# A two-layer decoder: units of a mixture laid out by place and then expert, masks applied by VectorE alone, and the last mixture in parts with routing on centred rows

**Profiler page.** The page is one execution under the profiler, slowest core; times in us unless marked ns, Lnnn a source line. Parts: engine busy times, 40 slices in busy tenths (PEclk is TensorE's granted clock), DMA queues, the critical chain, the costliest instruction groups (busy, mean ns, idle before and its releaser), DMA issues.

```text
span 140.8 us, 2885 instructions; the slowest of 8 cores (139.2 to 140.8 us)
## 1 busy us (share of the span) xinstructions
PE 118.9 (84%) x1093; PEld 89.4 (64%) x1093; DVE 94.7 (67%) x317; ACT 75.6 (54%) x228; POOL 25.9 (18%) x44
## 2 busy tenths in 40 slices
PE   6599789998989998998958888987989797996960
PEld 2173568675765898987744243665877695994950
DVE  3655995599914639996989879972779975424312
ACT  3030885637956799844251317683499997202010
POOL 3308300110001100637544310001100002020101
PEclk9999999999999999999999999999999999999998
DMA  4999999940000000000000000000000000000000
GB/s 127 201 276 279 381 316 324 301 111 6 0 0 5 0 0 0 5 0 0 0 2 0 0 5 0 0 5 0 0 2 5 0 0 2 5 0 0 19 0 19
DMA packets 2845, 8.43 MB, mean 60 GB/s; under 512 B 320, under 2 KB 1584, under 8 KB 2480
## 3 DMA queue, kind: packets, MB, share of 16 engines
q1 hardware_dynamic: 2832, 8.26, 19.8%
HBM read 7.73 MB, written 0.13 MB: 56 GB/s over the span
## 4 chain that ended last, share of the span: by engine, by line
PE 41%; DVE 23%; ACT 20%; issue 9%; POOL 3%; DMA 2%; POOLq 0%; DVEq 0%; ACTq 0%
ACT big L437 6%; PE banks L984 5%; PE banks L974 4%; PE banks L1172 3%; PE banks L1199 3%; PE banks L1000 3%; PE banks L1136 2%; DMA first<-x_dram 2%; ACT big L402 2%; DVE big L643 2%; ACT big L409 2%; DVE top L642 2%; DVE junk L704 2%; POOL rstd L314 2%; PE banks L1036 2%
## 5 line engine op out<-in xcount | busy, mean ns | idle before, releaser
L314 POOL TENSOR_TENSOR rstd<-variance,powers 128x1 f32<-128x1 f32 x14 | 7.8, 557 | 84.8 <-DVE variance L600 83.5
L984 PE MATMUL banks<-first,big 128*128 128x128 f32 (+1 forms) x96 | 14.1, 279 | 2.7 <-ACT big L402 2.3
L409 ACT ACTIVATE big<-banks 128x512 f32<-128x512 f32 (+1 forms) x24 | 13.8, 603 | 2.9 <-PE banks L984 2.6
L984 PEld LDWEIGHTS banks<-first,big 128*128 128x128 f32 (+1 forms) x96 | 10.4, 140 | 7.1 <-ACT big L402 4.0
L642 DVE TENSOR_REDUCE top<-banks 128x4 f32<-128x512 f32 (+1 forms) x18 | 12.1, 672 | 1.7 <-PE banks L974 1.7
L643 DVE TENSOR_TENSOR big<-banks,top 128x512 f32<-128x512 f32 (+1 forms) x18 | 12.2, 680 | 0.6
L437 ACT ACTIVATE big<-banks,top 128x120 f32<-128x120 f32 x32 | 11.6, 474 | 0.0
L437 ACT ACTIVATION_READ_ACCUMULATOR big<-banks,top 128x1 f32 x32 | 9.6, 321 | 0.0
L379 ACT ACTIVATE xT<-banks 128x128 f32<-128x128 f32 x10 | 2.8, 277 | 12.2 <-PE banks L909 12.2
L915 PE MATMUL banks<-zeros 128*128 128x512 bf16 x26 | 7.7, 390 | 1.8 <-DVE small L775 1.6
L402 ACT ACTIVATE big<-banks,top 128x128 f32<-128x128 f32 (+1 forms) x24 | 6.8, 375 | 4.1 <-DVE top L640 4.1
(11 more groups left out here) (222 smaller groups left out, 278.7 us busy)
## 6 DMA issues: line engine op xcount, KB each, us to landing
weights<-weights_dram SPq DMA_DIRECT2D x1, 1801.0 KB, 13.5
weights<-weights_dram SPq DMA_DIRECT2D x1, 1410.0 KB, 22.3
weights<-weights_dram SPq DMA_DIRECT2D x2, 512.0 KB, 16.0
weights<-weights_dram SPq DMA_DIRECT2D x1, 768.0 KB, 10.5
const<-c_dram SPq DMA_DIRECT2D x1, 512.0 KB, 14.4
weights<-weights_dram SPq DMA_DIRECT2D x1, 449.5 KB, 6.6
row_parts<-dense_part_ SPq DMA_DIRECT2D x3, 128.2 KB, 17.4
weights<-weights_dram SPq DMA_DIRECT2D x1, 259.0 KB, 15.3
```

Source lines behind the costliest of these rows:

```text
L314: pool.tensor_tensor(rstd[s][:, :], var[s][:, :], minus_half, ALU.pow).then_inc(ev[f"rstd{k}"][s], 1)
L409: act.activation(probs[s][0:keys, 4 * T * g:4 * T * g + 4 * T], b[s][g][0:keys, :], ACT.Exp, scale=scale)\
L984: last = pe.transpose(b[s][g][0:keys, T * j:T * j + T], shifted[s][:, at:at + keys], ident)
```

**Starting point.**

| what | value |
|---|---|
| median of 3 runs | 142.93 us (142.25 to 142.95) |
| the profiled execution's own time | 142.59 us |
| its span, slowest of 8 cores | 140.8 us (cores 139.2 to 140.8) |
| TensorE matmul / VectorE / ScalarE / GpSimd busy | 84% / 67% / 54% / 18% of the span |
| granted TensorE clock | 0.994 to 0.996 |
| chain that ended last, by engine | TensorE 41%, VectorE 23%, ScalarE 20%, issue 9%, GpSimd 3%, DMA 2% |

**Computes.**

```python
def _L0_ffn_ref(x, gate_w, We1, be1, We3, be3, We2, be2, Ws1, bs1, Ws3, bs3, Ws2, bs2):
    ...
    scores = softmax(xt @ gate_w.T)              # 16 experts
    top_w, top_i = top_k(scores, 2)
    ...
    def _lmlp(x, W1, b1, W3, b3, W2, b2):
        a = silu(_llinear(x, W1, b1)[..., 1:])
        s = a * _llinear(x, W3, b3)[..., 1:]
        h = concatenate([_time(s), s])           # _time(s) = sqrt(sum(s * s) + 1)
        return _llinear(h, W2, b2)
    def _lresnet(x, y, w):
        z = x + w * y
        inner = -z[..., :1] ** 2 + sum(z[..., 1:] ** 2)
        return z / sqrt(clip(-inner, EPS))
    # y starts at the origin; the two chosen experts in order of index, then the shared one:
    #   y = _lresnet(y, _lmlp(xt, expert), weight)
    ...
def _L1_ffn_ref(hidden_states, W_router, W1, b1, Wo, bo, ln_gamma, ln_beta):
    logits = x @ W_router                        # 4 experts
    expert_idx = argmax(logits)
    h = gelu(einsum('th,ehi->tei', x, W1) + b1)
    intermediate = einsum('te,tei->ti', one_hot(expert_idx), h)
    return _layer_norm(intermediate @ Wo + bo + x, ln_gamma, ln_beta)
...
x = x + _L0_ffn_ref(_layernorm(x), ...)
...
x = x + _L1_ffn_ref(_layernorm(x), ...)
```

**Change tried.**

- First mixture: the columns of the weights are laid out by place and then expert, so that each partition p of a 128-column chunk belongs to expert p % 16. A mask of 16 experts repeated 8 times then serves for all chunks. Both masks are made that wide, turned (two TensorE transposes, one ScalarE copy), and VectorE multiplies the hidden units by each, with the mask read again for each of the 8 chunks. `spread`, `last_mask_out` and GpSimd's `keep_last` are gone. The sums of squares by expert use the same layout, and so 16 columns for each of 4 groups where there were 4.
- Last mixture: routing takes x minus its mean, turned and copied by its own two steps, ahead of the normed x. The masks of the four experts are spread with the untransposed mask as the weights and the identity as the moving operand. The hidden layer, GELU and the output product come in three parts, of 2, 1 and 1 chunks, in three banks.
- The constants `sel` and `sel4` and one transfer are gone, and `ORDER` is a new one for every engine. The counts in `KEEP_WARM` stay; its step ahead of `f.out` is gone.

```diff
-           ("ones", 128), ("pick", 8), ("sel4", NF * 128), ("sel", 16 * 128)]
+           ("ones", 128), ("pick", 8)]
...
-    "pool": "010101001001000110111101001101",
-    "act": "010011000000101110101100011011110000010011110110110001011001001101101010100100110010111001000001"
-           "10111110100100101011000101010110111011",
-    "dve": "010101000011110000011110100011110100011010011000111010100100011000101100111100110011101000111100"
-           "000000101011111110010001111010001111",
-    "pe": "001101000011110000001101010110001011010111011000001101101101010101010110010010011111001000110110"
-           "011000001001011110011100001010100111010110011010110100010010011100010101011011011111",
+    "pool": "0101010010000101111101001011",
+    "act": "010101000000011111001100011011110000010011110110110001001101010100111010010110010101110000000110"
+           "111110100100101011000101011011001010101111",
+    "dve": "010101000011110000011110100011110100011010001101010101011001000101001011001111001100111010001111"
+           "0000000010101111111010000011111100001111",
+    "pe": "001101000011110000001001110110001011010111011000001101101101010101010101010010111010001101010010"
+           "1001000011111101100000011010011101010110101101010001010001110000110010110011011100111111",
...
-                def keep_last():
-                    pool.wait_ge(ev["mask_last"][s], nth(n, "mask_last"))
-                    pool.wait_ge(ev["hidden"][s], nth(n, "hidden", 1))
-                    pool.tensor_tensor(kept[s][:, 1024:2048], hid[s], mask_last[s][:, :], ALU.mult)\
-                        .then_inc(ev["kept_last"][s], 1)
...
-                    act.activation(mT[s][:, :], b[s][0][:, 0:64].bitcast(BF16), ACT.Copy).then_inc(ev["maskT"][s], 1)
-
-                def last_mask_out():
-                    act.wait_ge(ev["spread"][s], nth(n, "spread", 0))
-                    act.activation(mask_last[s][:, :], banks[s][:, 0:1024], ACT.Copy).then_inc(ev["mask_last"][s], 1)
...
-                def gelu():
-                    act.wait_ge(ev["fh"][s], nth(n, "fh"))
-                    act.activation(fg[s], b[s][2], ACT.Gelu).then_inc(ev["fact"][s], 1)
+                def gelu(k):
+                    act.wait_ge(ev["fh"][s], nth(n, "fh", k))
+                    bank, first_, width = ((2, 0, 2), (3, 2, 1), (0, 3, 1))[k]
+                    act.activation(fg[s][:, 128 * first_:128 * (first_ + width)], b[s][bank][:, 0:128 * width], ACT.Gelu)\
+                        .then_inc(ev["fact"][s], 1)
...
+                def centre():
+                    dve.tensor_scalar(junk[s][:, :], res[s][:, :], mv[0][s][:, 0:1], None, ALU.subtract)\
+                        .then_inc(ev["centred"][s], 1)
...
-                    by_part = mk[s][:, :].rearrange("p (a c) -> p a c", a=4)
                     for j in range(2):
-                        ins = dve.tensor_scalar(by_part[:, 0:3, NE * j:NE * j + NE],
-                                                k32("iota").unsqueeze(1).to_broadcast([128, 3, NE]),
+                        ins = dve.tensor_scalar(mk_pair[s][:, 128 * j:128 * j + 128].rearrange("p (a c) -> p a c", a=8),
+                                                k32("iota").unsqueeze(1).to_broadcast([128, 8, NE]),
                                                 sm[s][:, 24 + j:25 + j], None, ALU.is_equal)
                     ins.then_inc(ev["masks"][s], 1)
...
                 def keep():
 
                     dve.wait_ge(ev["hidden"][s], nth(n, "hidden", 1))
-                    dve.wait_ge(ev["spread"][s], nth(n, "spread", 1))
-                    dve.tensor_tensor(kept[s][:, 0:1024], banks[s][:, 0:1024], hid[s], ALU.mult)\
+                    dve.wait_ge(ev["maskT"][s], nth(n, "maskT"))
+                    dve.tensor_tensor(kept[s][:, 0:1024].rearrange("p (c t) -> p c t", c=8),
+                                      hid[s].rearrange("p (c t) -> p c t", c=8),
+                                      mT_pair[s][:, 0:T].unsqueeze(1).to_broadcast([128, 8, T]), ALU.mult)\
                         .then_inc(ev["kept"][s], 1)
+
+                def keep_last():
+                    dve.tensor_tensor(kept[s][:, 1024:2048].rearrange("p (c t) -> p c t", c=8),
+                                      hid[s].rearrange("p (c t) -> p c t", c=8),
+                                      mT_pair[s][:, T:2 * T].unsqueeze(1).to_broadcast([128, 8, T]), ALU.mult)\
+                        .then_inc(ev["kept_last"][s], 1)
...
                     for j in range(2):
-                        dve.tensor_tensor_reduce(out=kept_norms[s][:, NE * j:NE * j + NE].rearrange("p (j m) -> p j m", j=4),
-                                                 in0=b[s][2][:, 0:128].rearrange("p (j x) -> p j x", j=4)[:, :, 0:4],
-                                                 in1=mk[s][:, NE * j:NE * j + NE].rearrange("p (j m) -> p j m", j=4),
+                        dve.tensor_tensor_reduce(out=kept_norms[s][:, 4 * NE * j:4 * NE * j + 4 * NE].rearrange("p (j m) -> p j m", j=4),
+                                                 in0=b[s][2][:, 0:128].rearrange("p (j x) -> p j x", j=4)[:, :, 0:NE],
+                                                 in1=mk_pair[s][:, 128 * j:128 * j + NE].unsqueeze(1).to_broadcast([128, 4, NE]),
                                                  scale=1.0, scalar=0.0,
...
+                def flip_centred():
+                    pe.wait_ge(ev["centred"][s], nth(n, "centred"))
+                    pe.transpose(b[s][1][:, 0:T], junk[s][:, :], ident).then_inc(ev["cflip"][s], 1)
...
-                    pe.transpose(b[s][0][:, 0:64].bitcast(BF16), mk[s][:, :], k16("ident")).then_inc(ev["mflip"][s], 1)
-
-                def spread(j):
-
-                    if j == 1:
-                        pe.wait_ge(ev["maskT"][s], nth(n, "maskT"))
-                    else:
-                        pe.wait_ge(ev["mask_last"][s], nth(n, "mask_last"))
-                    for c in range(8):
-                        last = pe.matmul(b[s][c // 4][:, 128 * (c % 4):128 * (c % 4) + 128],
-                                         k16("sel")[:, 128 * (8 * j + c):128 * (8 * j + c) + 128], mT[s][:, :],
-                                         start=True, stop=True)
-                    last.then_inc(ev["spread"][s], 1)
...
-                    pe.matmul(to, mT[s][:, :], row("e" + "AB"[j]), start=True, stop=False)
+                    pe.matmul(to, mT_pair[s][:, T * j:T * j + T], row("e"), start=True, stop=False)
...
-                    pe.wait_ge(ev["xT6"][s], nth(n, "xT6"))
-                    pe.matmul(b[s][1][:, 128:128 + NF], xT[s][:, :], w(5, "r"), start=True, stop=True)\
+                    pe.wait_ge(ev["centredT"][s], nth(n, "centredT"))
+                    pe.matmul(b[s][3][:, 0:NF], cT[s][:, :], w(5, "r"), start=True, stop=True)\
                         .then_inc(ev["flogits"][s], 1)
 
                 def flip_chosen():
...
                     pe.transpose(b[s][1][:, 256:320].bitcast(BF16), mk[s][:, :], k16("ident")).then_inc(ev["fflip"][s], 1)
 
                 def spread_chosen():
-                    pe.wait_ge(ev["fmT"][s], nth(n, "fmT"))
+                    pe.wait_ge(ev["fchosen"][s], nth(n, "fchosen"))
                     for e in range(NF):
-                        last = pe.matmul(b[s][0][:, T * e:T * e + T], k16("sel4")[:, 128 * e:128 * e + 128], mT[s][:, :],
+                        last = pe.matmul(b[s][0][:, T * e:T * e + T], mk[s][:, e:e + 1].to_broadcast([128, 128]), k16("ident"),
                                          start=True, stop=True)
                     last.then_inc(ev["fspread"][s], 1)
 
-                def expert_hidden():
-
-                    pe.wait_ge(ev["fT"][s], nth(n, "fT"))
-                    for c in range(4):
-                        to = b[s][2][:, 128 * c:128 * c + 128]
+                def expert_hidden(k):
+
+                    if k == 0:
+                        pe.wait_ge(ev["fT"][s], nth(n, "fT"))
+                        pe.wait_ge(ev["fmT"][s], nth(n, "fmT"))
+                    for c in ((0, 1), (2,), (3,))[k]:
+                        to = b[s][(2, 2, 3, 0)[c]][:, (0, 128, 0, 0)[c]:(128, 256, 128, 128)[c]]
                         for e in range(NF):
                             pe.matmul(to, w(5, "w1")[:, FI * e + 128 * c:FI * e + 128 * c + 128],
                                       fT[s][:, T * e:T * e + T], start=(e == 0), stop=False)
                         last = pe.matmul(to, row("f1")[:, 128 * c:128 * c + 128], mT[s][:, :], start=False, stop=True)
                     last.then_inc(ev["fh"][s], 1)
 
-                def expert_out():
-                    pe.wait_ge(ev["fact"][s], nth(n, "fact"))
-                    chunked_output(fg, 4, w(5, "o"), "fo", "fy")
+                def expert_out(k):
+                    if k == 0:
+                        pe.matmul(b[s][1][:, 384:512], k16("ones"), row("fo"), start=True, stop=False)
```

(64 more changed lines are left out.)

60 lines of the change are left out of this document (27 added, 33 removed).

**Forecast.** No engine alone was taken to bound the kernel; chains of short dependent steps end both mixtures. The terms summed as 142.9 - 1.5 - 1.6 - 1.1 = 138.7 us, range 136.6 to 140.9 us.

**After the run.**

| | before | after |
|---|---|---|
| median of 4 runs, us | 142.94 (142.25 to 142.99) | 138.84 (138.67 to 139.72) |
| span of the profiled execution, slowest core, us | 140.8 | 137.2 |
| granted TensorE clock, over the cores | 0.994 to 0.996 | 0.996 to 0.999 |
| TensorE / VectorE / ScalarE / GpSimd busy | 84 / 67 / 54 / 18% | 85 / 70 / 54 / 16% |

The account below looks back on a forecast made before the run.

Parts of the forecast that it names:

- First mixture: 1.5 us forecast: First mixture, length chain behind the first batch element's masking: 1.5 us credited for the new order without spreading of masks.
- the step behind it: First mixture: without spreading by TensorE and ScalarE, the first batch element's masking need not wait until 59.77 us.
- little comes from that: First mixture: moving GpSimd's masking to VectorE brings little, as VectorE is nearly full there.
- 2.4 us of added masking against 2.0 us of stall: First mixture: two maskings of about 1.21 us added to VectorE, against about 2.0 us that GpSimd held it up.
- Last mixture, start of the hidden layer: 1.6 us forecast: Last mixture, second batch element: centred routing, an earlier turn and directly spread masks start hidden work about 1.6 us earlier.
- GELU and the output product in parts: 1.1 us forecast: Last mixture, second batch element: only a quarter of GELU and output product stays exposed, saving about 1.1 us.
- The other side: Both mixtures: added maskings cost 2.4 us, the stall was slack, centring undoes the last mixture's gain; 143.8 us, slower 0.03.

**Why the prediction was right, and where a step of it was not.**

**The time, and its main cause.** 138.7 us was forecast, within 136.6 to 140.9 us, and 138.84 us was measured against 142.94 us before. The largest single cause is that TensorE no longer spreads masks in the first mixture: with 32 matmuls of that shape put back, whose results nobody reads, the kernel took 140.41 us, 1.6 us more (1.4 us of it between the masks and the result of that mixture). The last mixture gives about 2.3 us, out of several causes: with that stage alone put back the kernel took 141.15 us.

**First mixture: 1.5 us forecast, 1.6 us in the trace.** The size was near, the step behind it fell, and so the nearness is luck: the forecast only credited the 1.5 us, to masking that need not wait for the spread masks until 59.77 us. The cause is TensorE's time. With the unread matmuls masking still started at 55.94 us, and yet the stretch from the masks to the result took 26.71 us, as long as before (26.50 us), against 25.28 us in the changed kernel. TensorE had been busy for 9.82 of the 10.43 us behind the second element's masks, and now is for 8.33 of 9.31 us; the forecast had named only VectorE as nearly full there (9.18 of the same 10.43 us). The spreading stood ahead of matmuls that both elements needed. The other 0.4 us come ahead of these masks (25.68 us from the first self-attention's result, 26.07 us before). They stay with the unread matmuls in place, so spreading is not their cause; which part of the change is, was not tried.

**VectorE and GpSimd: "little comes from that" was right.** The forecast set 2.4 us of added masking against 2.0 us of stall. With that operation alone moved to VectorE the kernel took 143.17 us, 1.003 of before; with it alone back on GpSimd, 139.21 us, and the stretch from the masks to the result 0.5 us longer (25.81 us).

**Last mixture, start of the hidden layer: 1.6 us forecast, 1.8 us in the trace.** Right in size. The masks come 1.1 us sooner behind the wide attention's result (4.59 us against 5.72 us), and from the masks to the first hidden matmul it is 1.47 us against 2.14 us, 0.7 us for spreading without a turn and a copy; no run took that last part out. Of the 1.1 us, centring is 0.35 us: so much later the hidden layer started with routing on normed rows at the same place. The rest, about 0.8 us, is put down to the place of the turn in TensorE's order, and no run took out just that. With the turn put behind the whole hidden layer and half the output product, the hidden layer started 1.6 us later.

**What the forecast did not see: the clock.** Two variants lost more than their steps. With the turn put late the kernel took 141.62 us. The order cost 1.6 us on every core of the profiled execution (13.31 us from the wide attention's result to the last one, against 11.68 us). On the slowest core alone, after a stretch with TensorE busy for 0.88 us of 2, the granted clock also fell from 1.00 to 0.50, and the hidden matmuls took 1.6 us more (14.94 us in all). With routing on normed rows the kernel took 141.12 us. The later rows cost 0.8 us on the three cores whose clock held, of which 0.45 us where TensorE waits for the first element's rows (0.86 us). On the five other cores the clock then fell as well, on the slowest to 0.61 and 0.54 in two stretches of 2 us, and cost another 1.6 us. The pauses alone don't decide it: the other cores had the same ones and kept 1.00, and so did all cores of the kernel before, which routed on normed rows, with a stretch of 0.93 us busy of 2. What decides is open. What is shown is that the changed kernel kept its clock on all eight cores of its profiled execution, and that centring gives this order 0.8 us even where the clock holds.

**GELU and the output product in parts: 1.1 us forecast, 0.5 us in the trace.** This term was mis-sized. The forecast counted what is left behind the hidden layer, and that was right: from the last GELU's start to the residual it is 0.86 us against 1.90 us before. It left out that the output product of the first half then stands inside the hidden layer in TensorE's order, which takes 4.76 us from its first matmul to the last GELU instead of 4.26 us. With both put together again the stretch was 0.4 us longer, and the kernel's time, 138.99 us, can't be told from 138.84 us.

**The other side.** That the added maskings and the centring steps would cost more than they bring (143.8 us) did not come: both maskings end at 62.79 us, and VectorE then still waits 0.28 us for ScalarE. The maskings do reach the chain by another way: ScalarE had waited for GpSimd's power of three sums, which takes 1.77 us beside them and took 0.86 us before.

**What to carry to other kernels.**

On a nearly full in-order engine, ask of each step what stands behind it: 32 small matmuls whose results nobody waits for cost 1.6 us, and one turn moved behind the rest of another element's hidden layer cost 1.6 us. Splitting a tail into parts hides only what has a free engine; the work of the parts on the same engine stays in the sum. Where TensorE pauses of under a microsecond sit in front of long matmul stretches, look at the granted clock by stretches and on every core after every reordering: an order that cost a few tenths of waiting cost a microsecond and a half of clock on some cores and nothing on others, and the slowest core sets the time.

**What the runs showed of the hardware.**

- GpSimd and VectorE hold each other up, both ways, where VectorE reads two operands from SBUF. A 16-element operation took 2.13 us beside GpSimd's masking and 0.17 us otherwise, a masking of 1.22 us took 2.64 us, and in return GpSimd's power of three sums took 1.77 us beside VectorE's SBUF maskings, against 0.86 us beside a masking that read one operand from PSUM. The Trainium skill, "SBUF — State Buffer", section "SBUF: two separate sides", says that the two engines share a pair of ports as an "exclusive lock", which a VectorE operation with two SBUF inputs takes as well, against a GpSimd operation that reads SBUF, for the whole instruction. The traces agree. The lock decided little of the time here: with one of the two maskings back on GpSimd the kernel took 139.21 us, against 138.84 us.
- TensorE's clock can fall to its lower level (1.2 GHz, granted 0.50) after pauses that are each shorter than 0.9 us, and the same instructions with the same pauses don't make it fall on every core. With the turn put late, core 0 fell after pauses of 0.37, 0.79 and 0.23 us (busy 0.88 us of 2), while core 1, with the same pauses (busy 0.85 us of 2), kept 1.00. With normed rows, five cores of eight fell after a pause of 0.86 us and three did not. The kernel before had pauses of 0.37 and 0.85 us (busy 0.93 us of 2) and kept 1.00 on all eight. What decides is open.
- A [128, 1024] masking by VectorE took 1.22 us with both operands in SBUF, one of them bf16 and read again for each chunk, and 1.21 us with one operand in PSUM. The saved spreading cost VectorE nothing.
